# Layer 0's attention weights: leaky-ReLU then exponential, in place of the maximum of two exponentials

**Trace summary.** One profiled execution on the slowest core, in us unless ns is written; L12 is line 12 of the kernel. 1 busy time (PEld: TensorE's weight loads), 2 busy tenths in 40 slices (PEclk: granted clock), 3 DMA queues, 4 the chain that ended last, 5 costly groups with the idle time before them and its releaser, 6 DMA issues.

```text
span 659.9 us, 12832 instructions
## 1 busy us (share of the span) xinstructions
PE 633.5 (96%) x4240; PEld 576.5 (87%) x4240; DVE 594.0 (90%) x1456; ACT 312.0 (47%) x643; POOL 378.8 (57%) x455
## 2 busy tenths in 40 slices
PE   4898999999999999999999999999999999999995
PEld 3787998989989898998989899898988989899884
DVE  5879999898998989899898989989899898989986
ACT  0426435463554536454453554545355453645524
POOL 2537458294674838568374765828467483843733
PEclk9988999999999999999999999999999999999998
DMA  8500210402204040030403004040220404011001
GB/s 285 185 1 33 97 33 1 160 1 69 93 1 160 0 157 2 30 129 0 159 0 119 39 0 159 0 159 0 76 82 0 159 0 159 0 40 56 9 26 64
DMA packets 12311, 45.25 MB, mean 69 GB/s; under 512 B 1536, under 2 KB 3584, under 8 KB 10240
## 3 DMA queue, kind: packets, MB, share of 16 engines
q1 hardware_dynamic: 12288, 44.97, 18.9%
HBM read 36.57 MB, written 8.39 MB: 68 GB/s over the span
## 4 chain that ended last, share of the span: by engine, by line
PE 60%; DVE 19%; issue 10%; POOL 6%; ACT 2%; DMA 1%; SPq 0%; POOLq 0%; DVEq 0%; ACTq 0%
PE bank L386 33%; PE bank L432 12%; PE bank L434 6%; DVE alpha L860 4%; DVE alpha L867 4%; POOL alpha_lo L1108 3%; POOL alpha_hi L1035 3%; PE bank L370 2%; PE bank L375 2%; PE bank L354 2%; PE bank L371 2%; DVE shared L919 1%; DVE g_lo L998 1%; DVE x1t_lo L730 1%; DMA shared<-in_ab_dram 1%
## 5 line engine op out<-in xcount | busy, mean ns | idle before, releaser
L386 PE MATMUL bank<-y_hi,alpha_hi 128*128 128x256 f32 (+1 forms) x512 | 147.5, 288 | 4.0 <-POOL alpha_lo L1108 2.2
L386 PE MATMUL bank<-y_hi,alpha_lo 128*128 128x256 f32 (+1 forms) x512 | 145.4, 284 | 0.0
L386 PE MATMUL bank<-y_lo,alpha_hi 128*128 128x256 f32 x512 | 145.1, 283 | 0.0
L1052 POOL TENSOR_SCALAR var<-mv 128x2 f32<-128x2 f32 x64 | 18.8, 293 | 166.4 <-DVE mv L897 150.2
L386 PEld LDWEIGHTS bank<-y_hi,alpha_hi 128*128 128x128 f32 x512 | 98.1, 192 | 9.5 <-POOL alpha_lo L1108 6.1
L1108 POOL TENSOR_TENSOR alpha_lo<-alpha,alpha_hi 128x512 fp32r<-128x512 f32 x63 | 101.7, 1614 | 5.3
L386 PEld LDWEIGHTS bank<-y_hi,alpha_lo 128*128 128x128 f32 x512 | 97.9, 191 | 0.6
L386 PEld LDWEIGHTS bank<-y_lo,alpha_hi 128*128 128x128 f32 x512 | 98.2, 192 | 0.0
L1035 POOL TENSOR_SCALAR alpha_hi<-alpha 128x512 fp32r<-128x512 f32 x63 | 53.9, 856 | 50.6 <-DVE alpha L867 50.6
L643 ACT ACTIVATE xw<-bank 128x256 f32<-128x256 f32 x64 | 24.4, 381 | 115.1 <-PE bank L432 108.9
L386 PE MATMUL bank<-v_hi,p_hi 128*128 128x258 f32 x256 | 74.8, 292 | 0.4 <-DVE p_lo L730 0.4
(11 more groups left out here) (120 smaller groups left out, 1872.6 us busy)
## 6 DMA issues: line engine op xcount, KB each, us to landing
adj_sb<-in_adj_t_dram SPq DMA_DIRECT2D x16, 1024.0 KB, 6.1
xt<-in_x_t_dram SPq DMA_DIRECT2D x16, 512.0 KB, 6.8
x_sb<-in_x_dram SPq DMA_DIRECT2D x16, 512.0 KB, 5.0
out_dram<-shared SPq DMA_DIRECT2D x15, 512.0 KB, 3.0
shared<-in_w_all_dram SPq DMA_DIRECT2D x3, 256.0 KB, 4.6
out_dram<-shared SPq DMA_DIRECT2D x2, 256.0 KB, 2.0
x_bv<-in_bk_dram SPq DMA_DIRECT2D x1, 384.0 KB, 7.2
shared<-in_wq_bq_dram SPq DMA_DIRECT2D x1, 257.0 KB, 7.1
```

What stands on the lines that cost most here:

```text
L386: last = pe.matmul(dst[:, 0:y.shape[-1]], a[:, j, nodes(t)], y[:, j, :], start=(j == 0 and n == 0), stop=(j == T - 1 and n == 2))
```

**Starting point.**

| what | before |
|---|---|
| median of three runs | 659.2 us |
| time range of the three runs | 658.98 to 660.24 us |
| span of the profiled execution | 659.9 us, 12832 instructions |
| TensorE matmul busy | 633.5 us (96%) |
| VectorE busy | 594.0 us (90%) |
| ScalarE busy | 312.0 us (47%) |
| GpSimd busy | 378.8 us (57%) |
| VectorE maximum, L860, x64 | 55.1 us, 861 ns each |
| VectorE multiply by adjacency, L867, x64 | 65.3 us, 1020 ns each |
| VectorE slope column, L779, x16 | 2.9 us, 180 ns each |
| ScalarE plain exponential, L681, x64 | 44.7 us, 698 ns each |
| ScalarE exponential with slope, L686, x64 | 44.9 us, 702 ns each |
| ScalarE copy SBUF to SBUF, L621, x64 | 40.3 us, 630 ns each |
| granted TensorE clock, 100 to 620 us | 1.00 |

**Computes.**

```python
Xw = X @ Wv + bv
sj = Xw @ aw[:d, 0]
si = Xw @ aw[d:, 0]
e = leaky_relu(sj[:, None, :] + si[:, :, None] + ab[0], negative_slope=0.2)
alpha_matrix = A * exp(e)
transition = alpha_matrix / (sum(alpha_matrix, -1, keepdims=True) + 1e-12)
for k in range(3):
    H = H + Xk @ Wk[k] + bk[k]
    Xk = einsum('bij,bjd->bid', transition, Xk)
x = layernorm(x + relu(H))
# layer 1: weight = A * exp(query @ key.T), rows normalised, times value
x = layernorm(x + layer1(x, A))
```

**Modification.** The two exponentials and the maximum give way to one leaky-ReLU (`Prelu` with `alpha=0.2`) and one exponential in place, both on ScalarE. The VectorE maximum, the tile `e2`, the slope column and their semaphores go. ScalarE's order in a step changes: two leaky-ReLUs and one exponential now stand ahead of `x1t_hi`, and one exponential behind `g_tiles`. The loop of pairs is written out on every engine, and its register values become constants.

```diff
@@ ScalarE
-                def exps(t):
+                def leaky(t):
                     if at.live(2):
                         if t == 0:
                             wait(act, si_done, at.done(2))
-                            wait(act, sj_slope_ready, at.done(2))
                         wait(act, alpha_lo_ready, at.tile(1, t))
-                        act.activation(alpha[:, t, :], SI[:, :], ACT.Exp, bias=u0[:, s2, t, D:D + 1])
-                        if t < 2:
-                            wait(act, max_ready, at.tile(1, t + 2))
-                        else:
-                            wait(act, max_ready, at.tile(2, t - 2))
-                        act.activation(e2[:, t % 2, :], SI[:, :], ACT.Exp, scale=NEG_SLOPE,
-                                       bias=sj_slope[:, t:t + 1]).then_inc(exps_ready, 1)
+                        act.activation(alpha[:, t, :], SI[:, :], ACT.Prelu, bias=u0[:, s2, t, D:D + 1],
+                                       alpha=NEG_SLOPE).then_inc(leaky_ready, 1)
+
+                def exp_alpha(t):
+                    if at.live(2):
+                        wait(act, leaky_ready, at.tile(2, t))
+                        act.activation(alpha[:, t, :], alpha[:, t, :], ACT.Exp).then_inc(exp_ready, 1)
 
                 if at.live(0):
-                    exps(0)
+                    leaky(0)
+                    leaky(1)
+                    exp_alpha(0)
 ...
-                exps(1)
-                exps(2)
+                leaky(2)
+                exp_alpha(1)
+                leaky(3)
+                exp_alpha(2)
                 if at.live(1):
                     g_tiles()
-                exps(3)
+                exp_alpha(3)
@@ VectorE
-                def a_max(t):
-                    if at.live(2):
-                        wait(dve, exps_ready, at.tile(2, t))
-                        dve.tensor_tensor(alpha[:, t, :], alpha[:, t, :], e2[:, t % 2, :], ALU.max).then_inc(max_ready, 1)
-
                 def a_mul(t):
                     if at.live(2):
-                        wait(dve, max_ready, at.tile(2, t))
+                        wait(dve, exp_ready, at.tile(2, t))
 ...
-                    sj_slopes(at)
 ...
-                    a_max(0)
 ...
-                a_max(1)
 ...
-                a_max(2)
 ...
-                a_max(3)
@@ TensorE (scores, and ty2 in the last steps)
-                        wait(pe, exps_ready, at.done(1))
+                        wait(pe, leaky_ready, at.done(1))
@@ all engines
         def steps(eng, step, first):
-            for it in range(first, FIRST_LOOPED):
-                step(Step(eng, None, it, {}))
-            with eng.Fori(1, PAIRS + 1) as pair:
-                values = {}
-                step(Step(eng, pair, 0, values))
-                step(Step(eng, pair, 1, values))
-            for it in range(LAST_LOOPED + 1, B + 1):
-                step(Step(eng, None, it, {}))
+            for it in range(first, B + 1):
+                step(Step(eng, it))
```

More of the change, by code:

```diff
@@ L38, in gnn_two_layer_kernel @@
     EPS = 1e-5
-    FIRST_LOOPED, LAST_LOOPED = 2, B - 3
-    PAIRS = (LAST_LOOPED - FIRST_LOOPED + 1) // 2
-    assert (FIRST_LOOPED, N, D) == (2, 512, 256) and 2 * PAIRS == LAST_LOOPED - 1
+    assert (N, D) == (512, 256)
     ctx = ExitStack()
@@ L80, in gnn_two_layer_kernel @@
         y2_lo = sb("y2_lo", [P, T, D], f32r)
-        sj_slope = sb("sj_slope", [P, T])
         alpha = sb("alpha", [P, T, N])
-        e2 = sb("e2", [P, 2, N])
         alpha_hi = sb("alpha_hi", [P, 2, T, N], f32r)
@@ L188, in gnn_two_layer_kernel @@
         xw1_ready, y2_hi_ready, y1_hi_ready = sem("xw1_ready"), sem("y2_hi_ready"), sem("y1_hi_ready")
-        exps_ready, out_ready = sem("exps_ready"), sem("out_ready")
+        leaky_ready, exp_ready, out_ready = sem("leaky_ready"), sem("exp_ready"), sem("out_ready")
         p_exp_ready, p_hi_ready = sem("p_exp_ready"), sem("p_hi_ready")
         x1t_hi_ready, g_hi_ready, v_hi_ready = sem("x1t_hi_ready"), sem("g_hi_ready"), sem("v_hi_ready")
-        u0_ready, y2_lo_ready, sj_slope_ready = sem("u0_ready"), sem("y2_lo_ready"), sem("sj_slope_ready")
+        u0_ready, y2_lo_ready = sem("u0_ready"), sem("y2_lo_ready")
         sum0_ready, inv0_ready = sem("sum0_ready"), sem("inv0_ready")
         y1_ready, y1_lo_ready = sem("y1_ready"), sem("y1_lo_ready")
-        max_ready, alpha_ready = sem("max_ready"), sem("alpha_ready")
+        alpha_ready = sem("alpha_ready")
         p_ready, p_lo_ready = sem("p_ready"), sem("p_lo_ready")
@@ L218, in gnn_two_layer_kernel, with __init__ @@
         class Step:
[L219 to L225, removed]
+            def __init__(self, eng, it):
+                self.eng, self.it = eng, it
             def tile(self, k, t):
[L229 to L232, removed]
+                return T * (self.it + k) + t + 1
             def chunk(self, k, c):
@@ L242, in loads @@
             def loads(self, k):
[L244 to L247, removed]
+                return 16 * ((self.it + k) // 2 + 1)
             def stores(self, k):
[L251 to L254, removed]
+                return 16 * (self.it + k + 1)
             def live(self, k):
-                return self.pair is not None or 0 <= self.it + k < B
+                return 0 <= self.it + k < B
             def is_step(self, it):
-                return self.pair is None and self.it == it
+                return self.it == it
             def slot(self, k):
@@ L265, in graph @@
             def graph(self, k):
-                return self.it + k if self.pair is None else self.pair * 2 + (self.it + k)
+                return self.it + k
         def steps(eng, step, first):
-            for it in range(first, FIRST_LOOPED):
-                step(Step(eng, None, it, {}))
-            with eng.Fori(1, PAIRS + 1) as pair:
-                values = {}
-                step(Step(eng, pair, 0, values))
-                step(Step(eng, pair, 1, values))
-            for it in range(LAST_LOOPED + 1, B + 1):
-                step(Step(eng, None, it, {}))
+            for it in range(first, B + 1):
+                step(Step(eng, it))
         def wait(eng, semaphore, count):
-            if not isinstance(count, int) or count > 0:
+            if count > 0:
                 eng.wait_ge(semaphore, count)
@@ L774, in y2_lo_tile @@
                 split_lo(y2_lo[:, t, :], xw_banks(at, t)[0][:, D:2 * D], y2_hi[:, t, 0:D]).then_inc(y2_lo_ready, 1)
[L776 to L780, removed]
             def xw_steps(at, tiles):
@@ L785, in xw_steps @@
                     y2_lo_tile(at, t)
-                if T - 1 in tiles:
-                    sj_slopes(at)
             def step(at):
@@ L967, in step @@
                 stat1(0)
-                if at.live(0):
-                    a_max(0)
                 inverse1(1)
@@ L976, in step @@
                         split_lo(x1t_lo[:, c, :], X1T[c][:, :], x1t_hi[:, c, :]).then_inc(x1t_lo_ready, T // C)
-                if not at.live(0):
-                    a_max(0)
                 inverse1(2)
@@ L1112, in step @@
             def step(at):
-                if at.live(2) and not (at.pair is None and at.it == -2):
+                if at.live(2) and not at.is_step(-2):
                     xt_split(at)
```

**After the run.** New time over old: 0.9667, so faster.

The kernel after takes 638.4 us (median of four runs, 637.75 to 639.1), the kernel before 659.2 us on the same chip. The ratio is 0.9667, with a 95% interval of 0.9643 to 0.9691: 3.3% faster, 20.7 us.

A forecast was written before the change was run, and what follows sets the result against it. TensorE was taken to bound the steady steps; 15 us of its waits over 14 steps plus 3 us from the filling made 18 us, giving 641 us, put at 643 for waits reappearing elsewhere, range 637 to 651.

The forecast's parts named there:

- two small terms: Pipeline filling, 3 us for the first two steps together, and writing the loop out, counted as nothing.
- an allowance: For waits that reappear elsewhere after the change: the forecast was 643 us where the terms gave 641.
- the named waits: TensorE's weight loads waiting behind VectorE's queue, 260 to 620 us: 9.8 us, 1.06 us a step, nearly all to come back.
- the 58 us taken from VectorE: 55.1 us of maxima and 2.9 us of slope columns; beyond the forecast gain, the rest was hidden behind TensorE.
- VectorE reaches the residual, g_lo and v_lo 1 to 3 us sooner: Between the `pv` tiles and the next scores; more than the longest TensorE wait of 0.6 us.
- Four of eight ScalarE operations as long as a copy: Each step: ScalarE keeps eight operations; the in-place exponential should cost like the SBUF copy, 630 ns against 702.
- room for a third one ahead of x1t_hi: The third operation there fits into ScalarE's idle time and the two `pv` tiles TensorE still has.
- The first two steps give 3 us: Pipeline filling: maxima stand openly in the chain, one of 1.78 us; 3 us together, as GpSimd's splits then take over.
- Writing the loop out counts as nothing: Loop of pairs written out: no gain counted, since no wait of TensorE falls to it.
- The strongest way to slower: ScalarE table switches between leaky-ReLU and exponential, six a step, 7.7 us: about 715 us; chance of slower 0.09.

**Why the prediction was right.**

Forecast were 643 us in a range of 637 to 651 and a chance of 0.88 for faster; measured were 638.4 us. The main cause is the four VectorE maxima of each step. They stood in the stretch in which TensorE waits for VectorE. With only them put back into the new kernel the time went from a ratio of 0.967 to 1.005 of the kernel before, and the step from 37.99 to 39.24 us; that overstates their worth by some 7 us (the old kernel with only its loop written out took 656.9 us, this one 663.8), likely since in ScalarE's new order VectorE also waits before a maximum, 11.8 us in the whole run and 3.1 before. With the loop back in the new kernel (and an identity as long as the leaky-ReLU in its place) 20.3 us were still gained, so the loop is not the main cause. The mechanism was forecast rightly; two small terms were put too low and an allowance was not needed, and all three erred to the same side.

- *TensorE bounds the steps, and the named waits are what can be had, 1.06 us in each of 14 steps, 15 us.* Right. The step went from 39.11 to 37.99 us, 14.6 us over thirteen steps, and TensorE's weight loads from 260 to 600 us had no listed wait instead of 9.4 us. The steps of the new kernel are equal to within 0.01 us, and 96% of its chain there is TensorE: TensorE's own instructions are the bound now. So the rest of the 58 us taken from VectorE brought nothing.

- *VectorE reaches the residual, g_lo and v_lo 1 to 3 us sooner.* Right: counted from the step's first write of `alpha` they ended 2.1, 1.8 and 2.0 us sooner on average. Of the 2.0 us for `v_lo` 1.12 shortened the step, and the rest is reserve. In the step looked at closely the residual ended 2.2 us sooner, and only 1.74 us of that are the two maxima ahead of it. The products with the adjacency shrank too, from 1.63 and 1.67 us to 1.15 and 0.98: the first now has less of GpSimd's subtraction of `xt` to wait out, and the second starts ahead of the next subtraction instead of behind it. Five products that started while such a subtraction ran ended 0.54 to 0.56 us after its end (at 330.33 against 329.79 and 333.42 against 332.86 in the kernel before, 315.62 against 315.06 in the kernel after, 326.02 against 325.48 and 329.11 against 328.56 with the maxima of tiles 0 and 1 put back). The Trainium skill, "SBUF — State Buffer", section "SBUF: two separate sides", says that VectorE operations with two SBUF inputs and GpSimd share a port pair that the one that starts first holds for its whole instruction. The traces agree. The product of 0.98 us fits as well: it started at 316.01, while GpSimd's `alpha_hi` split ran from 315.84 to 316.46, and ended 0.53 us after that split. The maximum at 325.39 in the kernel before started ahead of GpSimd and took 0.69 us, no more than an undisturbed product (0.68).

- *Four of eight ScalarE operations as long as a copy, and room for a third one ahead of x1t_hi.* Right. The exponential in place took 641 ns (the copy 630), the leaky-ReLU 692. No wait for x1t_hi or x1t_lo is listed for the G product in the new kernel.

- *The first two steps give 3 us.* Too small. Step 0 began 8.0 us sooner in the profiles; the new kernel with the maxima put back began it 5.2 us later, so the maxima's part in the filling is about 5.2 us, of the 8.2 us that VectorE was busy with them there. In the thirteen steps 1.25 us of some 3.3 a step came through.

- *Writing the loop out counts as nothing.* Too small. In the kernel before, writing out the loop alone gave 4.1 us (2.8 to 5.8 by its interval). In the new kernel putting it back took 640.7 us, a ratio of 0.9690 against 0.9667; the intervals overlap, so 1.5 us are not clear of noise there, and the step stayed at 37.99 us. That the loop lengthened the steps of the kernel before is not shown: they fell by 0.12 us on average with it written out, but the single steps of one profile differ by 0.7 us, those of the other by 1.1, and VectorE's products with the adjacency alone took 1.6 us less in all (65.3 to 63.7), as much as the thirteen steps gained. Most of the rest lies before step 0, and 2.9 of those 3.2 us even ahead of the first write of `alpha`, long before the first looped step. Why is open. In the profile before, a small load landed 0.7 us later and VectorE's setup operations then fell together with a GpSimd split (one took 1.54 us instead of 0.41), but each kernel has one profile, and which of this the loop causes wasn't tried.

- *The strongest way to slower, a table switch at each change of function.* It did not occur: one table load of 1283 ns in the whole run, before and after.

The allowance of 2 us for waits that reappear elsewhere was not needed either. It and the 2.2 us by which the maxima in the filling were put too low make 4.2 of the 4.6 us between 643 and 638.4; the loop, put at nothing, gave between 1.5 us, which noise could make, and 4.1, so the terms do not add up more closely than that.

**What to carry to other kernels.**

When one engine bounds a kernel, the gain from relieving another in the steady steps is capped by the waits of the bounding engine in the stretch where the work is taken out: sum them per step, and take that and no more (here 1.06 us read, 1.12 measured, of 3.6 us taken out). The same operation costs differently by its place. Two maxima cost 0.75 us a step where their work and what they pushed exceeded the reserve ahead of TensorE's need, and 0.22 us where VectorE had idle time and a reserve. A reserve read from a trace must be reduced by what the added work pushes into collisions: 1.74 us of maxima moved the result by 2.7 us, as two products then met more of GpSimd's work. The filling of a pipeline hides less (5.2 of 8.2 us came through), so it is to be summed by itself from the chain.

**What the runs showed of the hardware that was not expected.**

A VectorE product of two SBUF tiles (128x512, float32) takes 0.68 us undisturbed. Started behind a GpSimd subtraction it ended 0.54 to 0.56 us after that one's end in all five cases named above, for a total of 1.15 to 1.68 us. The same holds behind a short GpSimd split of 0.62 us (0.98 us in all). Counted over the timelines of the seven kernels, 267 products and maxima that started while a GpSimd instruction ran and took over 0.70 us ended 0.53 to 0.56 us after its end, and none that started ahead of GpSimd was lengthened. The GpSimd operation is hit as well when it starts second: the two `xt_hi` splits took 1.67 us together beside a maximum and 1.20 us without it.

Removing the maxima did not only free 58 us of VectorE. The busy time of its other operations moved too: the 64 products with the adjacency fell from 65.3 to 59.2 us, and GpSimd's `alpha_hi` from 53.9 to 48.0 us.
